# Value products and output projections of two head pairs in every second interval, with both outputs in one PSUM bank

## The diff under test

Intervals with even j take the product with the values of pairs j - 2 and j - 1, one after the other, into columns 0 to 255 and 256 to 511 of score[0], round both in one instruction of ScalarE and one of VectorE, and project both one after the other; odd intervals take neither. `prob_t` and `o_t` become twice as large; `e_x` is halved to make room. The last two pairs of a batch are taken in interval 0 of the next.

```diff
--- before.py
+++ after.py
@@ -148,7 +148,7 @@
         mask_in = sb("mask_in", [P, 2, STEPS // 4, S], U8)
         mask_add = sb("mask_add", [P, 4 * RING, NK], BF16)
 
-        e_x = sb("e_x", [P, 4, C])
+        e_x = sb("e_x", [P, 2, C])
         lin_q = sb("lin_q", [P, KC, S])
         lin_k = sb("lin_k", [P, TT, C])
         lin_v = sb("lin_v", [P, TT, KC, NL])
@@ -173,8 +173,8 @@
         prob = sb("prob", [P, 4, PW])
         total = sb("total", [P, STEPS])
         inv_total = sb("inv_total", [P, STEPS])
-        prob_t = sb("prob_t", [P, 2, 3, S])
-        o_t = split("o_t", [P, S])
+        prob_t = sb("prob_t", [P, 4, 3, S])
+        o_t = split("o_t", [P, 2, S])
 
         z2 = z
         stats = sb("stats", [P, TT, 6])
@@ -411,7 +411,8 @@
 
             def scores(p, j):
                 wait(pe, masked_ready, STEPS * p + 4 * j)
-                wait(pe, o_ready, PAIRS * p + j - 1)
+                if j % 2 == 1:
+                    wait(pe, o_ready, PAIRS // 2 * p + j // 2)
                 pe.wait_ge(k_ready, PAIRS * p + j + 1)
                 pe.wait_ge(q_ready, PAIRS * p + j + 1)
                 for t in range(TT):
@@ -464,18 +465,18 @@
                     rows = KT_TILES[k]
                     for i in range(2):
                         h = 2 * j + i
-                        mm = pe.matmul(score[0][half(i), 0:S], v_s[0:rows, k, h * DK:h * DK + DK],
-                                       prob_t[0:rows, i, k, :], start=(k == 0), stop=(k == 2))
+                        mm = pe.matmul(score[0][half(i), j % 2 * S:j % 2 * S + S], v_s[0:rows, k, h * DK:h * DK + DK],
+                                       prob_t[0:rows, 2 * (j % 2) + i, k, :], start=(k == 0), stop=(k == 2))
                 mm.then_inc(out_full, 1)
 
             def output(b, j):
 
                 if j == 0:
                     wait(pe, o_proj_free, b)
-                pe.wait_ge(o_ready, PAIRS * b + j + 1)
+                pe.wait_ge(o_ready, PAIRS // 2 * b + j // 2 + 1)
                 for t in range(TT):
                     mm = multiply(o_proj[:, t * C:t * C + C],
-                                  tuple(o[:, t * P:t * P + P].unsqueeze(1) for o in o_t),
+                                  tuple(o[:, j % 2:j % 2 + 1, t * P:t * P + P] for o in o_t),
                                   tuple(w[:, j:j + 1, :] for w in wo), 1, first=(j == 0 and t == 0),
                                   last=(j == PAIRS - 1), skip_group_check=True)
                 if j == PAIRS - 1:
@@ -565,13 +566,15 @@
                     if j == PAIRS - 1 and front:
                         pe.wait_ge(x1_split, p + 2)
                         queries(p + 1, 0)
-                    if attend:
+                    if attend and j % 2 == 0:
                         pe.wait_ge(masked_ready, STEPS * p + 4 * j + 1)
                     if j == 0 and route:
                         if not attend:
-                            pe.wait_ge(o_ready, PAIRS * p - 1)
+                            pe.wait_ge(o_ready, PAIRS // 2 * p - 1)
+                        weighted_values(p - 1, PAIRS - 2)
                         weighted_values(p - 1, PAIRS - 1)
-                    if j > 0 and attend:
+                    if j > 0 and j % 2 == 0 and attend:
+                        weighted_values(p, j - 2)
                         weighted_values(p, j - 1)
                     others(p, j)
                     if attend:
@@ -584,8 +587,10 @@
                     if attend:
                         transposes(p, j, 2)
                     if j == 0 and route:
+                        output(p - 1, PAIRS - 2)
                         output(p - 1, PAIRS - 1)
-                    if j > 0 and attend:
+                    if j > 0 and j % 2 == 0 and attend:
+                        output(p, j - 2)
                         output(p, j - 1)
                     if attend:
                         transposes(p, j, 3)
@@ -631,14 +636,14 @@
             def copy_transposed(p, j, m):
                 t, i = m // 2, m % 2
                 act.wait_ge(prt_full, STEPS * p + 4 * j + m + 1)
-                wait(act, out_full, PAIRS * p + j)
-                act.activation(prob_t[:, i, :, t * P:t * P + P],
+                wait(act, out_full, PAIRS * p + j - 1)
+                act.activation(prob_t[:, 2 * (j % 2) + i, :, t * P:t * P + P],
                                prt[m % 2][:, 0:PW].rearrange("p (k q) -> p k q", k=3), ACT.Copy
                                ).then_inc(prob_t_ready, 1)
 
             def round_output(b, j):
                 act.wait_ge(out_full, PAIRS * b + j + 1)
-                act.activation(o_t[0][:, :], score[0][:, 0:S], ACT.Copy).then_inc(o_rounded, 1)
+                act.activation(flat(o_t[0]), score[0][:, :], ACT.Copy).then_inc(o_rounded, 1)
 
             def others(p, j):
                 attend, front, route = parts(p)
@@ -654,7 +659,7 @@
                 if j == 2 and front:
                     for k in range(KC):
                         act.wait_ge(lin_q_full, KC * n + k + 1)
-                        act.activation(e_x[:, TT + k, :], score[1 + k][:, 0:S], ACT.Exp).then_inc(exp_ready, 1)
+                        act.activation(e_x[:, k, :], score[1 + k][:, 0:S], ACT.Exp).then_inc(exp_ready, 1)
                 if j == 3 and attend:
                     values(p, 1, 3)
                 if j == 4:
@@ -757,15 +762,14 @@
                                   ALU.mult).then_inc(dve_weighted, 1)
 
             def output_rest(b, j):
-                dve.wait_ge(o_rounded, PAIRS * b + j + 1)
-                dve.tensor_tensor(o_t[1][:, :], score[0][:, 0:S], plain(o_t[0][:, :]), ALU.subtract
-                                  ).then_inc(o_ready, 1)
+                dve.wait_ge(o_rounded, PAIRS // 2 * b + j // 2 + 1)
+                dve.tensor_tensor(flat(o_t[1]), score[0][:, :], plain(flat(o_t[0])), ALU.subtract).then_inc(o_ready, 1)
 
             def feature(n, i, ps, dst, link):
 
                 dve.wait_ge(exp_ready, 4 * n + i + 1)
-                link(dve.tensor_scalar(e_x[:, i, :], e_x[:, i, :], 1.0, None, ALU.min))
-                dve.scalar_tensor_tensor(out=dst, in0=ps[:, 0:C], scalar=0.0, in1=e_x[:, i, :],
+                link(dve.tensor_scalar(e_x[:, i % 2, :], e_x[:, i % 2, :], 1.0, None, ALU.min))
+                dve.scalar_tensor_tensor(out=dst, in0=ps[:, 0:C], scalar=0.0, in1=e_x[:, i % 2, :],
                                          op0=ALU.max, op1=ALU.add).then_inc(feature_ready, 1)
 
             def key_features(n, link):
```

## What the kernel has to compute

```python
att = jnp.einsum('bhqd,bhdk->bhqk', q, k_new) * scale
att_k = jnp.where(attention_mask, -jnp.inf, att[..., :nk])
att = jax.nn.softmax(jnp.concatenate([att_k, att[..., nk:]], axis=-1), axis=-1)
out = jnp.einsum('bhqk,bhkd->bhqd', att, v_new)              # the product with the values
out = out.transpose(0, 2, 1, 3).reshape(b_s, nq, H * D_V)
return out @ Wo.T + bo                                       # the output projection
```

## Where the time went without the edit

| | |
|---|---|
| median of 3 runs | 2827.62 us (2824.0 to 2829.18) |
| profiled execution | 2825.2 us, span 2823.4 us, granted clock 0.97 |
| PE, DVE, ACT, POOL busy | 93%, 61%, 62%, 59% of the span |
| interval 1 of one batch | 1055.78 to 1065.58 us |
| interval 3 | 999.53 to 1008.85: PE busy 9.32 of 9.32, DVE 6.50, ACT 6.00, POOL 6.16 |
| interval 5 | 1018.12 to 1027.69: PE busy 9.57 of 9.57, DVE 5.82, ACT 5.39, POOL 4.98 |
| interval 7 | 1036.53 to 1047.10: PE busy 10.57 of 10.57, DVE 7.59, ACT 6.46, POOL 6.87 |

### Profiler output for the unedited kernel

The page is one execution under the profiler, slowest core; times in us unless marked ns, Lnnn a source line. Parts: engine busy times, 40 slices in busy tenths (PEclk is TensorE's granted clock), DMA queues, the critical chain, the costliest instruction groups (busy, mean ns, idle before and its releaser), DMA issues. The chain is left out here.

```text
span 2823.4 us, 66037 instructions
## 1 busy us (share of the span) xinstructions
PE 2612.6 (93%) x18368; PEld 2041.3 (72%) x18368; DVE 1726.0 (61%) x6379; ACT 1762.9 (62%) x4892; POOL 1659.8 (59%) x1641
## 2 busy tenths in 40 slices
PE   3999999999999999999999999999999999959920
PEld 2777777777777777777777777777777777649920
DVE  2566666666666666666666666666666666535556
ACT  2666666666666666666666666666666666636623
POOL 1656666666666666666666666666666666510057
PEclk9999999999999999999999999999999999979965
DMA  6001100110110111101100111010111110033146
GB/s 226 29 29 35 31 25 32 35 34 30 33 32 27 34 34 33 32 28 33 32 23 24 32 32 32 28 32 25 31 32 31 31 31 15 13 148 137 69 149 216
DMA packets 67917, 137.91 MB, mean 49 GB/s; under 512 B 9031, under 2 KB 17618, under 8 KB 65440
## 3 DMA queue, kind: packets, MB, share of 16 engines
q1 hardware_dynamic: 61728, 125.00, 13.7%
q0 software_dynamic: 6144, 12.37, 1.5%
HBM read 108.20 MB, written 33.55 MB: 50 GB/s over the span
## 5 line engine op out<-in xcount | busy, mean ns | idle before, releaser
L998 POOL TENSOR_SCALAR prob<-prob,inv_total 128x333 f32<-128x333 f32 x512 | 593.3, 1159 | 729.3 <-DVE inv_total L751 729.3
L745 DVE CUSTOM_DVE_ANT_0 masked<-score,mask_add 128x333 f32<-128x333 f32 x1024 | 475.8, 502 | 707.1 <-PE score L425 692.2
L628 ACT ACTIVATE prob<-masked,low 128x333 f32<-128x333 f32 x1024 | 576.1, 565 | 252.7 <-DVE low L745 252.7
L635 ACT ACTIVATE prob_t<-prt 128x384 f32<-128x384 f32 x1024 | 474.7, 493 | 197.6 <-PE prt L453 197.6
L453 PE MATMUL prt<-consts,prob 128*128 128x128 f32 x3072 | 461.8, 273 | 2.1 <-POOL prob L998 1.8
L453 PEld LDWEIGHTS prt<-consts,prob 128*128 128x128 f32 x3072 | 361.2, 145 | 44.5 <-issue 37.9
L467 PE MATMUL score<-prob_t,v_s 128*64 128x256 f32 (+1 forms) x3072 | 388.7, 388 | 1.0 <-ACT prob_t L635 0.7
L425 PE MATMUL score<-k_s,q_s 64*128 64x333 f32 x2048 | 356.1, 466 | 0.0
L963 POOL TENSOR_SCALAR mask_add<-mask_in 128x1024 bf16<-128x1024 uint8 x256 | 272.4, 1064 | 21.6
L467 PEld LDWEIGHTS score<-prob_t,v_s 128*64 128x64 f32 (+1 forms) x3072 | 198.1, 136 | 110.9 <-issue 0.9
L971 POOL TENSOR_TENSOR v_s<-v_s,v_bias 128x512 f32<-128x512 f32 (+1 forms) x192 | 244.7, 1275 | 29.1 <-ACT v_s L621 18.7
(11 more groups left out here) (173 smaller groups left out, 6085.1 us busy)
## 6 DMA issues: line engine op xcount, KB each, us to landing
mask_in<-in_mask SPq DMA_DIRECT2D x128, 256.0 KB, 2.8
f_t_in<-in_f_t SPq DMA_DIRECT2D x32, 333.0 KB, 3.0
x_t_in<-in_x_t SPq DMA_DIRECT2D x32, 256.0 KB, 2.8
x_in<-in_x SPq DMA_DIRECT2D x32, 256.0 KB, 3.1
x_dram<-x SPq DMA_DIRECT2D x32, 256.0 KB, 2.1
wi_in<-in_wi SPq DMA_DIRECT2D x8, 1024.0 KB, 6.1
wo_in<-in_wo_e SPq DMA_DIRECT2D x8, 1024.0 KB, 8.3
base<-x_dram SPq DMA_DIRECT2D x32, 256.0 KB, 3.8
```

Source lines behind the costliest of these rows:

```text
L628: act.activation(prob[:, m, 0:NK], masked[:, m, :], ACT.Exp, bias=low[:, c:c + 1], scale=-1.0, accum_out=total[:, c:c + 1]).then_inc(prob_ ...
L635: act.activation(prob_t[:, i, :, t * P:t * P + P], prt[m % 2][:, 0:PW].rearrange("p (k q) -> p k q", k=3), ACT.Copy).then_inc(prob_t_ready, 1)
L745: dve.tensor_tensor_reduce(masked[:, m, :], score[m][:, 0:NK], mask_add[:, c % (4 * RING), :], -SCALE, 3e38, ALU.add, ALU.min, low[:, c:c ...
L998: pool.tensor_scalar(prob[:, m, 0:NK], prob[:, m, 0:NK], inv_total[:, c:c + 1], None, ALU.mult).then_inc(pool_weighted, 1)
```

## On the chip

New time over old: 1.0217, so slower.

The changed kernel takes 2888.03 us (median of 4 runs, 2886.78 to 2890.37) against 2827.66 us before: ratio 1.0217, 95% interval 1.0203 to 1.0232, that is 60.4 us slower.

The account below looks back on a forecast made before the run. TensorE was taken to bound the kernel; a gain of 37 us less a loss of 28 us left 9 us less, 2819 us. It predicted 2820 us, range 2794 to 2852.

Parts of the forecast that it names:

- What bounds the kernel: Attention intervals: TensorE busy in the whole of every stretch, clock 1.00; only gaps between matmuls and newly exposed waits can move.
- The gain from merging: Values products and projections taken two behind one another: 1.16 us won for each batch, times 32, 37 us.
- the saving needs a split-weight group behind the product: Values product: about 0.3 us won where a split-weight group follows (intervals 1 and 3), some 0.1 us in 5 and 7.
- The projection: Projection takes 0.79 us; a second one directly behind it perhaps 0.70 us.
- The loss in interval 1: Last transposes wait for the weighting behind the residual, interval 2's third score for key features: some 0.9 us, times 31, 28 us.
- interval 3 just escapes: Interval 3: by the same reckoning as for interval 1, it just avoids those waits.
- The way to the other side: Strongest contrary case: intervals 3, 5 and 7 stall like interval 1, 0.4 us each, 37 us more, 2856 us; slower 0.31.

## Review

### Why the prediction was wrong

The prediction was 2820 us, within 2794 to 2852, with 0.46 for faster and 0.31 for slower. It came out at 2888.03 us against 2827.66 us before, beyond the range and on the slower side.

**Main cause.** VectorE masks the four banks of scores one after the other, bank 3 last, and a group that reuses a bank has to wait for its mask. In intervals 3 and 7 of a batch's eight (0 to 7) the product with the values had filled that time. With it moved away, TensorE reached the next group too early: in interval 3 (values into bank 3) and interval 7 (ranks into bank 3) it stood 0.78 us by the profile, about 1.0 us of interval length, for VectorE's fourth mask, and in intervals 1 and 2 it lost 1.25 us to VectorE's order, in which the residual of the batch before stands ahead of the last weighting. With the groups in intervals 3 and 7 put in the order of the masks the kernel took 2841.72 us, with the residual moved behind the key features 2848.99 us, with both 2803.21 us: of the changed kernel's 2888.03 us, turning these orders took away 46.3, 39.0 and together 84.8 us, more than the whole loss of 60.4 us.

**What bounds the kernel: right.** TensorE showed no gap in these intervals before, so every stop that a shorter interval exposed went into the time, 1.94 us for each of 32 batches.

**The gain from merging: right in kind, its terms off.** Removing the product from interval 1 was to shorten the 2.00 us from the last query matmul to the second matmul of the next group to about 0.35; it measured 0.34, and the first transposes came 4.93 us into the interval in place of 6.58, 1.65 us as forecast. For the pairs 5 and 6, 7 and 0 only 0.19 us each was put in (0.1 for the product, 0.09 for the projection); the pair 5 and 6, the one without a stop, won 0.34 us. The reason given for the difference, that the saving needs a split-weight group behind the product, was wrong. In interval 5 the group behind (`wproj`) is plain float32, and the time from the last query matmul to the group after it (`wgate`) fell from 3.49 to 1.84 us, by the same 1.65 us. Before and after:

```profile
1020.13 0.28 PE L360 MATMUL proj<-x_t_hi,wq_lo 128*128 128x256 f32 x1
...
1023.62 0.95 PE L360 MATMUL score<-wgate,tok_t 128*128 128x8 f32 x8
```

```profile
1043.78 0.28 PE L360 MATMUL proj<-x_t_hi,wq_lo 128*128 128x256 f32 x1
...
1045.62 0.95 PE L360 MATMUL score<-wgate,tok_t 128*128 128x8 f32 x8
```

The second product in interval 6 cost 1.30 us more, so the product alone won 0.35 us. The projection won nothing: without it interval 5 is 0.71 us shorter at its end (from the third transposes to the next scores 0.75 us in place of 1.46), and the second one adds 0.71 us to interval 6 (2.17 in place of 1.46). For the pairs 1 and 2, 3 and 4 the forecast was 0.39 us each; with both orders turned they won 0.36 and 0.23 us.

**The loss in interval 1: right in place and mechanism, too small.** The weighting of the last step behind the residual and the late key features were named, at 0.9 us; they cost 1.25 us against the undisturbed pair, and moving the residual gave 39 us back, not 28. The transposes' wait was 0.32 us by the profile, and the scores of interval 2 took 2.14 us in place of 1.39.

**The step that failed: "interval 3 just escapes".** It was checked only at the end of the interval, for its transposes and for the banks of the next scores, and there it held: none of these waits shows in interval 3, nor with both orders turned, at 7.10 us. It was not checked at the start. That could be read before: the fourth mask of interval 3 ended 3.0 us into it, and without the product the group for bank 3 is wanted at 2.1 us. Interval 7 has the same group order. The way to the other side that was named, 0.4 us in each of intervals 3, 5 and 7 at 2856 us, had the side right, but the wait was another one, 1.0 us long, in 3 and 7 only; interval 5 begins with bank 1 and has no stop.

**VectorE beside GpSimd.** Part of interval 1's loss goes with VectorE operations that take longer beside GpSimd. The last operation of the residual takes 0.65 us and ends at 1008.82, when GpSimd's mask instruction ends (1007.74 + 1.05 = 1008.79), and the weighting takes 0.89 us during GpSimd's addition to x_in; with the residual moved, at other times, they take 0.17 and 0.40 us. The Trainium skill, page "SBUF — State Buffer", section "🔬 SBUF: two separate sides", says that VectorE and GpSimd share one port pair, and that a GpSimd operation, or a VectorE operation in a two-port mode or with two inputs in SBUF (beside a GpSimd operation that reads SBUF), holds it as an exclusive lock to its end while the other waits. The trace agrees for the residual's operation, which ends 0.03 us after GpSimd's. For the weighting it is not so plain: with the residual moved it took its 0.40 us (from 1069.94) while GpSimd was weighing another step (1069.55 to 1070.68), so not every GpSimd instruction holds it up. The 0.48 and 0.49 us stood in the trace of the kernel before too (0.65 and 0.89 us); what the change did was to take away the time that hid them. How much of the 39.0 us is due to them and how much to the order itself, no run separates.

### What to carry to other kernels

Work that is moved out of an interval was also time for the other engines. Before moving it, take every wait behind it, at the start of what follows as well as at the end, and read how long that wait's condition has been met already; that slack, not the engine's busy share, is what may be removed. Where banks come free one after the other, let the groups that reuse them come in the same order. A stop that is cured may move to the next place with little slack, here from interval 7 to interval 0, so the cure is to be measured interval by interval.

### What was unexpected of the hardware

Entering and leaving the product with the values costs TensorE about 0.2 us beside the matmuls. The time from its start to that of the next group was 1.45 us, but its removal from interval 1 gave 1.66 us (2.00 to 0.34), and a second product directly behind the first cost about 1.3 us: for two there were 2.75 us from the start to the next group, in interval 6 of the changed kernel.

The small router operations of VectorE on 128x2 elements take either about 0.16 us or about 1 us (0.93 to 1.21 us), and which ones are slow changes with the timing. Interval 7 of the changed kernel, VectorE and GpSimd:

```profile
1065.20 1.05 POOL L967 TENSOR_SCALAR mask_add<-mask_in 128x1024 bf16<-128x1024 uint8 x1
...
1065.32 0.94 DVE L876 SCALAR_TENSOR_TENSOR kept_rank<-rank 128x2 f32<-128x2 f32 x1
1066.29 0.17 DVE L878 TENSOR_SCALAR beyond<-rank 128x2 f32<-128x2 f32 x1
1066.33 2.50 POOL L975 TENSOR_TENSOR v_s<-v_s,v_bias 128x512 f32<-128x512 f32 x2
...
1066.49 1.13 DVE L879 SCALAR_TENSOR_TENSOR slot_f<-top_f,kept_rank 128x2 f32<-128x2 f32 x1
```

`kept_rank` starts within GpSimd's mask and ends with it (1066.26 against 1066.25); `beyond` starts between two GpSimd instructions and takes 0.17 us. In the kernel before, it was the other way round: `kept_rank` 0.16 us, `beyond` 1.14 us. So the length of this chain, and with it the first mask of interval 0, seems to hang on GpSimd's timetable (no run moved GpSimd's work alone), and a row's duration in one kernel is no constant of the operation.

In interval 0, where the loop over batches turns, the first mask starts 0.84 us after VectorE's last router operation in the changed kernel with both orders turned (groups in intervals 3 and 7, residual in interval 1), and the profile puts it down to the score matmul, which had begun 2.05 us earlier:

```profile
1037.67 0.16 DVE L884 SCALAR_TENSOR_TENSOR weight<-rank,p_top 128x2 f32 x1
1038.67 0.51 DVE L751 CUSTOM_DVE_ANT_0 masked<-score,mask_add 128x333 f32<-128x333 f32 x1 [0.84 <-PE score L426]
```

Elsewhere the first mask comes about 1.0 us after that matmul, so the score is hardly what was waited for; what fills the 0.84 us stays open. It belongs to the stop that remains in interval 0.
